# One block for all engines, expert blocks that two experts share, numbers read by rows, and an output copied before its last rows are scattered

## The chip, the cores and the metric

One NeuronCore of a Trainium2 chip runs the whole layer in one launch. The metric is the device time of one execution in microseconds (us), the median of the runs shown. Profiles are of one execution. Engines are called TensorE (PE in the rows, PEld its weight loads), VectorE (DVE), ScalarE (ACT), GpSimd (POOL) and SyncE (SP).

## The reference, cut to what matters

A graph layer over 1250 nodes of 512 values and 40000 edges, then a mixture of experts on the nodes. Only the end of it is changed in substance:

```
xn = layernorm(x)
x = x + gnn(xn, src, dst, edge_attr_20, edge_weight, edge_attr_3) + linear_attention(xn)
z = layernorm(x)                              # 1250 x 512
logits = z @ router_w.T                       # 8 experts
topk_vals, topk_idx = top_k(logits, 2)
topk_w = softmax(topk_vals)
# for each node and each of its 2 experts e, with weight w:
g = z @ w_gate[e];  u = z @ w_up[e]           # 512 -> 1024
x = x + w * ((silu(g) * u) @ w_down[e])       # 1024 -> 512
```

Everything is float32. 1250 nodes with two experts each give 2500 (node, expert) pairs.

## The kernel before

The program goes through stages, each written as one instruction stream per engine with semaphores between them.

**Front.** Edges are sorted into tiles by GpSimd's indirect DMAs (line 411, one column of 128 edges each) while the other engines make the edges' filters, the node table and the attention. Numbers of tiles and groups that the later stages use as addresses are put into one-partition rows (`st_tile`, `st_group`, `perm`) and read by `value_load`, one number at a time, into registers of SP, ACT and DVE.

**Edge loop.** A pass is six steps of four tiles. For each tile TensorE makes a filter (line 1178, 128 x 512), VectorE multiplies it with gathered node rows (lines 1150 and 1152), and TensorE adds up (lines 1186 and 1191): four products, each on 32 of the array's 128 columns, write the four quarters of one bank's partitions. ScalarE seeds banks with a bias (line 1112), copies the turned hidden values (line 1106), and at the end of each step reads one number (line 1116) and copies the step's sums to SBUF (line 1119).

**Sums and nodes.** After the edge loop the block of instructions is closed (`first_blocks.close()`, line 1229): all engines meet there. A second block subtracts neighbouring groups on VectorE (line 1254), turns them on TensorE and places them. A third block (lines 1321 to 1533) makes the two node layers, the residual sum, the normalised rows `z`, writes both to DRAM (`out_sums`, called `acc` in the code, and `z_rows`), makes logits, and routes. The routing is a string of small VectorE operations, nearly each of them followed by a wait for its own end (`link(...)`): the two largest logits, a count of pairs per expert, the first block of each expert (`starts`), and a slot for each pair (`slots`). Each expert's pairs fill whole blocks of `BLK` = 128 slots of their own; what is left of its last block is padded with dump rows.

**Experts.** A fourth block. GpSimd scatters (node, weight) into a slot list by 20 indirect DMAs (`enter`, line 1586). The node numbers of blocks 0 and 1 are found early by one-hot products, those of later blocks are read back from the slot list (`ids`). Per block of 128 slots: GpSimd gathers 128 rows of `z` (line 1591), VectorE turns them by 16 transposes of 32-row strips (line 1695) into `zN` and copies it to `zT` (line 1689). TensorE then makes the hidden values turned, with the expert's weights as the stationary operand and `zT` as the moving one, 128 columns at a time, and goes on to the product with `w_down` two slices behind:

```
for m in range(HM):                                     # 8 slices of 128 hidden values
    pe.wait_ge(hid_slots, b * HM + (m + 1))
    for w, o in ((wgate, 0), (wup, BLK)):
        for j in range(DJ):                             # 4; line 1656
            matmul(GU[m % 2][:, o:o + BLK], w[u][:, j, m * P:(m + 1) * P], zT[:, j, :])
    if m >= 2:
        down(m - 2)                                     # line 1648: hid[:, m] x wdown, 128 x 512
```

ScalarE applies SiLU to each slice (line 1673), VectorE multiplies it by the up half (line 1741); ScalarE copies the block's result from PSUM (`yraw`, line 1676), VectorE scales it (`gate`, line 1728), and GpSimd adds its rows to `out_sums` by an accumulating indirect DMA (`give`, line 1596). Weights of 6.3 MB per expert stand in two buffers; SP loads expert e + 2 into the buffer of e when the last block of e has been multiplied (`y_mm`, line 1576). A register loop of TensorE runs over the blocks of each expert; its ends are read by `value_load` (lines 1638 and 1639). After the last block, its rows are added to `out_sums`, then ScalarE's queue copies `out_sums` to the output in one DMA of 2.5 MB (line 1679).

## Time and profile before

| | |
|---|---|
| runs | 1619.48, 1625.81 and 3113.41 us; median 1625.81 |
| profiled execution | 1625.64 us, span 1623.9 us in the trace |
| granted TensorE clock, mean | 0.939 of full speed |
| busy share of the span | PE 88%, DVE 58%, POOL 47%, ACT 40% |
| edge loop | about 466 to 1000 us of the span |
| sums, node layers, routing | 1000 to 1094 us |
| experts | 1094 us to the end |

The span is what the trace covers; 1.7 us of the execution lie outside it. The time of 3113.41 us stands alone and is taken for a disturbed run.

### The profile page before, as it was taken

The page shows a single profiled execution, that of the slowest core. Times are in us where ns is not written, and L with a number is a line of the kernel's source. Part 1 is how long each engine was busy: PE and PEld are TensorE (multiplying, and loading weights), DVE is VectorE, ACT ScalarE, POOL GpSimd, SP SyncE. Part 2 cuts the span into 40 slices and gives each one's busy share as a digit, 9 for nine tenths or more (in the row PEclk, how much of TensorE's full clock was granted, in tenths as well). Part 3 has the DMA queues.
Part 4 walks back from the last instruction along what each step waited for, and adds up shares of the span by engine and source line. Part 5 has one row for each costly group of instructions (what it writes and reads, how often), then busy time and mean ns, then how long its engine had stood idle before and what let it go on. Part 6 is the DMA issues. An engine that isn't in the chain of part 4 may idle for free. (4 is left out here: it accounts for less than half of the span.)

```text
span 1623.9 us, 29618 instructions
## 1 busy us (share of the span) xinstructions
PE 1430.3 (88%) x8535; PEld 874.5 (54%) x8536; DVE 943.4 (58%) x2354; ACT 649.4 (40%) x1226; POOL 766.1 (47%) x783
## 2 busy tenths in 40 slices
PE   6466998677679999999999997767999999999995
PEld 4243543343334444444444444566787877877784
DVE  8745766578557777777777776553333333333332
ACT  2364555544346666666666664520111111111110
POOL 3777777777755665565665653006111111111111
PEclk8777999989889999999999998867999999999998
DMA  4874333333288888888888888721155154255113
GB/s 147 335 243 149 111 115 118 116 112 106 102 265 251 247 252 246 252 248 246 249 248 249 251 237 203 275 108 15 35 173 179 23 179 118 89 181 181 26 20 82
DMA packets 130911, 275.35 MB, mean 170 GB/s; under 512 B 21286, under 2 KB 68090, under 8 KB 129906
## 3 DMA queue, kind: packets, MB, share of 16 engines
q0 software_dynamic: 50432, 151.03, 31.3%
q1 hardware_dynamic: 80354, 121.25, 22.6%
q10 hardware_dynamic: 80, 2.56, 0.5%
q8 instruction: 17, 0.28, 0.1%
q14 instruction: 28, 0.23, 0.0%
HBM read 211.81 MB, written 65.50 MB: 171 GB/s over the span
## 5 line engine op out<-in xcount | busy, mean ns | idle before, releaser
L1082 POOL DMA_INDIRECT shared<-node_table,shared x343 | 325.2, 948 | 222.3 <-DVE msg L1150 131.4
L1656 PEld LDWEIGHTS psum<-zT,shared 128*128 128x128 f32 x2944 | 350.3, 193 | 85.9 <-issue 70.5
L1656 PE MATMUL psum<-zT,shared 128*128 128x128 f32 x2944 | 356.1, 277 | 14.0 <-DVE zT L1689 9.4
L411 POOL DMA_INDIRECT edge_list<-rec,place x313 | 316.1, 1010 | 99.4 <-issue 95.2
L1152 DVE TENSOR_TENSOR msg<-shared,psum 128x768 f32<-128x768 f32 x339 | 320.3, 945 | 0.0
L1178 PE MATMUL psum<-wf,hT 128*128 128x512 f32 x678 | 316.2, 609 | 1.4 <-ACT psum L1112 1.3
L1112 ACT COPY psum<-bias 128x512 f32<-128x512 f32 x343 | 202.1, 590 | 205.0 <-DVE msg L1152 188.7
L1150 DVE TENSOR_TENSOR msg<-shared,psum 128x256 f32<-128x256 f32 x339 | 140.4, 414 | 146.3 <-PE psum L1178 144.1
L1673 ACT ACTIVATE sg<-psum 128x128 f32<-128x128 f32 x184 | 51.1, 278 | 394.1 <-PE psum L1656 394.1
L1178 PEld LDWEIGHTS psum<-wf,hT 128*128 128x128 f32 x678 | 122.7, 191 | 159.8 <-issue 144.9
L1741 DVE TENSOR_TENSOR hid<-sg,psum 128x128 f32<-128x128 f32 x184 | 50.7, 286 | 264.8 <-ACT sg L1673 264.1
L1648 PE MATMUL psum<-shared,hid 128*128 128x512 f32 x368 | 180.8, 593 | 0.0
L1596 POOL DMA_INDIRECT out_sums<-yo,to x23 | 37.7, 1637 | 297.5 <-DVE yo L1728 297.5
L428 PE MATMUL psum<-wf,fT 128*128 128x512 f32 (+1 forms) x158 | 96.1, 693 | 86.3 <-DVE rec L755 85.5
L1191 PE MATMUL psum<-msg,shared 128*32 128x256 f32 x2016 | 124.2, 379 | 0.0
L1695 DVE STREAM_TRANSPOSE zN<-zb 32x128 f32<-32x128 f32 x384 | 116.1, 302 | 9.0 <-DMA zb<-z_rows,first_ids 3.5
L1191 PEld LDWEIGHTS psum<-msg,shared 128*32 128x32 f32 x2016 | 65.5, 110 | 79.1 <-issue 50.3
L1119 ACT COPY shared<-psum 128x1024 f32 x84 | 85.0, 1012 | 16.7 <-issue 16.4
L1186 PE MATMUL psum<-msg,shared 128*32 128x512 f32 x672 | 89.5, 605 | 0.0
L624 ACT ACTIVATE soft<-psum 128x512 f32<-128x512 f32 (+1 forms) x79 | 46.4, 587 | 107.7 <-PE psum L428 97.2
L428 PEld LDWEIGHTS psum<-wf,fT 128*128 128x128 f32 (+1 forms) x158 | 27.6, 209 | 113.3 <-issue 108.0
L1586 POOL DMA_INDIRECT slot_list<-pair,slots x20 | 24.3, 1214 | 105.5 <-issue 105.5
(280 smaller groups left out, 1498.9 us busy)
## 6 DMA issues: line engine op xcount, KB each, us to landing
shared<-edge_list SPq DMA_DIRECT2D x356, 130.0 KB
shared<-in_L_ffn_w_gate SPq DMA_DIRECT2D x8, 2048.0 KB, 7.9
shared<-in_L_ffn_w_up SPq DMA_DIRECT2D x8, 2048.0 KB, 12.6
shared<-in_L_ffn_w_down SPq DMA_DIRECT2D x8, 2048.0 KB, 17.4
shared<-node_table,shared POOLq DMA_INDIRECT x343
edge_list<-rec,place POOLq DMA_INDIRECT x313, 2.6
raw<-in_records SPq DMA_DIRECT2D x19, 256.0 KB, 3.4
xrow<-in_x SPq DMA_DIRECT2D x10, 250.0 KB
```

The costliest lines, as they stand in the source:

```text
L411: nc.gpsimd.indirect_dma_start(out=edge_list, out_offset=bass.IndirectOffsetOnAxis(ap=place[:n_, c:c + 1].bitcast(U32), axis=0), in_=rec[: ...
L428: nc.tensor.matmul(HP[u % 2][:, 0:k_ * P // W], fT[:k_, g % 2, u % FG, :], wf1[:k_, 0:k_ * P // W], start=True, stop=True).then_inc(quad_m ...
L1082: nc.gpsimd.indirect_dma_start(out=gat[:, k % G, :], out_offset=None, in_=table, in_offset=bass.IndirectOffsetOnAxis(ap=ix, axis=0)).then_ ...
L1112: nc.scalar.copy(WP[k % TS][:], bias[:]).then_inc(seeded, 1)
L1150: nc.vector.tensor_tensor(m[:, 0:8:7, :], g[:, 0:P].unsqueeze(1).to_broadcast([P, 2, P]), w[:, 0:2 * P].rearrange("p (a f) -> p a f", a=2) ...
L1152: nc.vector.tensor_tensor(m[:, 1:7, :].rearrange("p (a i) f -> p a i f", a=2), g[:, P:D].rearrange("p (i f) -> p i f", i=3).unsqueeze(1).t ...
L1178: nc.tensor.matmul(WP[k % TS][:], hT[:, (k // TS) % 2, (k % TS) * P:(k % TS + 1) * P], wf2[:], start=False, stop=True, skip_group_check=Tr ...
L1186: nc.tensor.matmul(SUMS[j * W:(j + 1) * W, 0:4 * P], er[:, u, j, RO:RO + W], msg[:, (u % 2) * TS + j, 0:4, :].rearrange("p c f -> p (c f)" ...
L1191: ins = nc.tensor.matmul(SUMS[j * W:(j + 1) * W, 4 * P:8 * P].rearrange("w (c f) -> w c f", f=P)[:, 0:v + 1:v, :], er[:, u, j, RO + v * W: ...
L1648: ins = nc.tensor.matmul(bank[4][:], hid[:, m, :], wdown[u][:, m, :], start=(m == 0), stop=(m == HM - 1))
L1656: ins = nc.tensor.matmul(GU[m % 2][:, o:o + BLK], w[u][:, j, m * P:(m + 1) * P], zT[:, j, :], start=(j == 0), stop=(j == DJ - 1))
L1695: ins = nc.vector.transpose(zN[q * W:(q + 1) * W, :, i * W:(i + 1) * W], zb[i * W:(i + 1) * W, :].rearrange("t (j p) -> t j p", j=DJ)[:, : ...
```

## The change

1. **One block.** The four blocks of instructions become one (`blocks`, closed at the very end). In place of the meetings stand waits for what each engine needs: `sums_read` ahead of the subtraction on VectorE, `placed_a` to `w_scaled` ahead of the node layers on TensorE, `edges_over` on ScalarE, `agg_turned` on SP, `routed` (1: `starts` is written, 2: the weights of the pairs are) ahead of the experts, and the DMAs' semaphores `z_out` and `acc_in` ahead of GpSimd's first gather.
2. **Shared expert blocks.** Pairs are laid out in halves of 64 slots. Between two neighbouring experts lie one or two blocks whose low half belongs to the first and whose high half to the second. Each expert has at least one block alone. `starts` holds 15 runs of blocks: alone, shared, alone, and so on. In a shared block each product is two, with 64 slots each: `zT[:, j, lo:hi]` is now the stationary operand, and the weights (512 columns at a time) are the moving one, in all blocks. The hidden values therefore come out untransposed, [slot, hidden], and TensorE turns them (`turn_hidden`, 4 transposes per half of the hidden values) before the down product; ScalarE copies the turned values to SBUF (`hidT`). SiLU and the multiplication work on 128 x 512 twice per block where they worked on 128 x 128 eight times. On VectorE the scaling of the block before and the transposes of the next block's rows now stand ahead of the two multiplications.
3. **Rows of numbers.** `read_row` reads several neighbouring numbers into registers by one call: ScalarE's six groups at the head of a pass, SP's four tiles of a step, TensorE's five run ends per pair of experts, and the offsets in the front.
4. **The output.** In the last block GpSimd gathers the sums of the last block's rows (`sums_in`) once all earlier additions have landed; SP then copies `out_sums` to the output; the last block's rows are scaled and added on VectorE to `sums_in` and scattered into the output once that copy has landed (`stored`).

The core of the diff (indentation cut):

```diff
+HALF = BLK // 2
+NBLK = 2 * N // BLK + 3 * EX + 2
...
+def read_row(eng, row, min_val, max_val):
+    return nc.values_load_multi_w_load_instructions(row, engines=(eng.engine,), min_val=min_val, max_val=max_val)[1]
...
-        def store_sums(st):
-            b = act.value_load(st_group[0:1, bass.ds(st, 1)], min_val=0, max_val=NG - 1)
+        def store_sums(st, b):
...
         with act.Fori(0, n) as it:
+            groups = read_row(act, st_group[:].rearrange("p i u -> p (i u)")[:, bass.ds(it * 8, NU)], 0, NG - 1)
...
-    first_blocks.close()
-    with nc.Block() as block:
+    if True:
...
+    wait_alone(sp, summed, n * NU + 2)
+    wait_alone(sp, made, n * (2 * NS) + 2 * LEAD)
+    sp.sem_inc(edges_over, 1)
...
+    wait_alone(dve, sums_read, n_passes(dve) * NU + 1)
...
+        sp.wait_ge(agg_turned, NG)
...
+        pe.wait_ge(placed_a, NG)
+        pe.wait_ge(placed_b, NG - BY_ACT)
+        pe.wait_ge(placed_c, BY_ACT)
+        pe.wait_ge(w_scaled, 1)
...
-        link(nc.vector.tensor_tensor_scan(start_f[:, 1:], cnt_f[:], zero80[:, 0:EX], 0.0, ALU.add, ALU.max))
-        link(nc.vector.scalar_tensor_tensor(off_e[:], start_f[:, 0:EX], float(BLK), before[:, 0:NC_ * EX:NC_], ALU.mult, ALU.subtract))
-        nc.vector.tensor_copy(starts[:], start_f[0:1, :])
+        link(nc.vector.tensor_tensor_scan(low[:], cnt_f[:], zero80[:, 0:EX], 0.0, ALU.add, ALU.max))
+        link(nc.vector.tensor_copy(cnt_i[:], low[:]))
+        link(nc.vector.tensor_scalar(cnt_i[:], cnt_i[:], 1, None, ALU.bitwise_and))
+        nc.vector.tensor_scalar(share[:, EX:], cnt_i[:, EX - 1:], -1.0, None, ALU.mult)
+        nc.vector.tensor_scalar(runs[:, :, 1], cnt_i[:], -1.0, 2.0, ALU.mult, ALU.add)
+        link(nc.vector.tensor_scalar(share[:, 1:EX], cnt_i[:, 0:EX - 1], -1.0, 2.0, ALU.mult, ALU.add))
+        link(nc.vector.tensor_tensor(cnt_f[:], cnt_f[:], share[:, 0:EX], ALU.subtract))
+        link(nc.vector.tensor_tensor(cnt_f[:], cnt_f[:], share[:, 1:], ALU.subtract))
+        link(nc.vector.tensor_scalar(runs[:, :, 0], cnt_f[:], 0.5, 1.0, ALU.mult, ALU.max))
+        link(nc.vector.tensor_tensor_scan(start_f[:, 1:], runs[:].rearrange("p e k -> p (e k)"), zero80[:, 0:2 * EX], 0.0, ALU.add, ALU.max))
+        nc.vector.tensor_copy(starts[:], start_f[0:1, :]).then_inc(routed, 1)
+        nc.vector.tensor_scalar(low[:], share[:, 0:EX], 1.0, None, ALU.subtract)
+        link(nc.vector.scalar_tensor_tensor(high[:], runs[:, :, 0], 2.0, share[:, 0:EX], ALU.mult, ALU.add))
+        nc.vector.tensor_scalar(high[:], high[:], 1.0, None, ALU.add)
+        nc.vector.scalar_tensor_tensor(off_e[:], share[:, 0:EX], -0.5, start_f[:, 0:2 * EX:2], ALU.mult, ALU.add)
         dve.wait_ge(p_mm2, 2)
         by_c = lambda a: a.rearrange("p (e c) -> p c e", c=NC_)
         link(nc.vector.tensor_tensor(pos[:CR], by_c(bank[7][:CR, 0:NC_ * EX]), by_c(before[:CR, 0:NC_ * EX]), ALU.add))
-        link(nc.vector.tensor_tensor(pos[:CR], pos[:CR], off_e[:CR, :].unsqueeze(1).to_broadcast(R_), ALU.add))
+        each = lambda a: a.unsqueeze(1).to_broadcast(R_)
+        link(nc.vector.tensor_tensor(pos[:CR], pos[:CR], each(before[:CR, 0:NC_ * EX:NC_]), ALU.subtract))
+        nc.vector.scalar_tensor_tensor(pos_2[:CR], each(off_e[:CR, :]), float(BLK), pos[:CR], ALU.mult, ALU.add)
+        nc.vector.scalar_tensor_tensor(t1[:CR], pos[:CR], 1.0 / HALF, each(low[:CR, :]), ALU.mult, ALU.is_lt)
+        link(nc.vector.scalar_tensor_tensor(t2[:CR], pos[:CR], 1.0 / HALF, each(high[:CR, :]), ALU.mult, ALU.is_ge))
+        link(nc.vector.tensor_tensor(t2[:CR], t2[:CR], t1[:CR], ALU.subtract))
+        link(nc.vector.scalar_tensor_tensor(pos[:CR], t2[:CR], float(HALF), pos_2[:CR], ALU.mult, ALU.add))
...
+    eng.wait_ge(routed, STARTS)
+    return eng.value_load(starts[0:1, LAST_RUN:LAST_RUN + 1], min_val=LAST_RUN, max_val=NBLK)
...
+            end = sp.value_load(starts[0:1, bass.ds(e2 * 4 + (2 * u + 2), 1)], min_val=1, max_val=NBLK)
...
+    sp.wait_ge(last_in, 16)
+    flat = lambda a: a.rearrange("n d -> (n d)").rearrange("(a b) -> a b", a=80)
+    sp.dma_start(flat(out), flat(acc[0:N, :])).then_inc(stored, 16)
+    sp.wait_ge(stored, 16)
...
+    pool.wait_ge(routed, PAIRS)
     enter(0, 2)
+    for u in range(ZB):
+        pool.wait_ge(z_out[u], 16 * len(range(u, NC_, ZB)))
+    pool.wait_ge(acc_in, 16 * NC_)
...
+    pool.dma_start(last_to[:], slot_list[bass.ds(nb * BLK - BLK, BLK), :]).then_inc(to_in, 16)
+    wait_alone(pool, to_in, nb * 16)
     wait_alone(pool, y_out, nb * 16 + (LISTED - 16))
-    pool.dma_start(to[:], slot_list[bass.ds(nb * BLK - BLK, BLK), :]).then_inc(to_in, 16)
-    wait_alone(pool, to_in, nb * 16)
-    give(nb + 1)
+    nc.gpsimd.indirect_dma_start(out=sums_in[:], out_offset=None, in_=acc,
+                                 in_offset=bass.IndirectOffsetOnAxis(ap=last_to[:, 0:1].bitcast(U32), axis=0)).then_inc(last_in, 16)
+    wait_alone(pool, gated, nb + 1)
+    pool.wait_ge(stored, 16)
+    nc.gpsimd.indirect_dma_start(out=out, out_offset=bass.IndirectOffsetOnAxis(ap=last_to[:, 0:1].bitcast(U32), axis=0),
+                                 in_=yo[:], in_offset=None, bounds_check=N - 1, oob_is_err=False).then_inc(last_out, 16)
+    pool.wait_ge(last_out, 16)
...
+    def run_blocks(first, end, parts):
+        with pe.Fori(first, end) as b:
+            def hidden(dest, w, h_):
+                for j in range(DJ):
+                    for lo, hi, u in parts:
+                        ins = nc.tensor.matmul(dest[lo:hi, :], zT[:, j, lo:hi], w[u][:, j, h_ * D:(h_ + 1) * D],
+                                               start=(j == 0), stop=(j == DJ - 1), skip_group_check=True)
+                ins.then_inc(gu_mm, 1)
+            def turn_hidden(h_):
+                pe.wait_ge(hid_done, b * 2 + (h_ + 1))
+                for q in range(DJ):
+                    ins = nc.tensor.transpose(TURNED[h_][:, q * BLK:(q + 1) * BLK], hid[:, h_, q * P:(q + 1) * P], ident)
+                ins.then_inc(hid_turned, 1)
+            def down(m):
+                for lo, hi, u in parts:
+                    ins = nc.tensor.matmul(Y[lo:hi, :], hidT[:, m, lo:hi], wdown[u][:, m, :],
+                                           start=(m == 0), stop=(m == HM - 1), skip_group_check=True)
+                if m == HM - 1:
+                    ins.then_inc(y_mm, 1)
+            pe.wait_ge(zt_done, b + 1)
+            hidden(GATE[0], wgate, 0)
+            hidden(UP[0], wup, 0)
+            hidden(GATE[1], wgate, 1)
+            turn_hidden(0)
+            hidden(UP[1], wup, 1)
+            pe.wait_ge(hid_copied, b * 2 + 1)
+            pe.wait_ge(y_bank, b + 1)
+            for m in range(HM // 2 - 1):
+                down(m)
+            turn_hidden(1)
+            down(HM // 2 - 1)
+            pe.wait_ge(hid_copied, b * 2 + 2)
+            for m in range(HM // 2, HM):
+                down(m)
+    def alone(u):
+        return [(0, BLK, u)]
+    def beside(u):
+        return [(0, HALF, u), (HALF, BLK, 1 - u)]
+    pe.wait_ge(w_in_s[0], 48)
+    with pe.Fori(0, EX // 2 - 1) as e2:
+        at = read_row(pe, starts[0:1, bass.ds(e2 * 4, 5)], 0, NBLK)
         for u in range(2):
-            first = pe.value_load(starts[0:1, bass.ds(e2 * 2 + u, 1)], min_val=0, max_val=NBLK)
-            end = pe.value_load(starts[0:1, bass.ds(e2 * 2 + (u + 1), 1)], min_val=1, max_val=NBLK)
-            wait_alone(pe, w_in_s[u], e2 * 48 + 48)
-            with pe.Fori(first, end) as b:
-                pe.wait_ge(zt_done, b + 1)
-                def down(m):
-                    pe.wait_ge(hid_slots, b * HM + (m + 3))
-                    if m == 0:
-                        pe.wait_ge(y_bank, b + 1)
-                    ins = nc.tensor.matmul(bank[4][:], hid[:, m, :], wdown[u][:, m, :], start=(m == 0), stop=(m == HM - 1))
-                    if m == HM - 1:
-                        ins.then_inc(y_mm, 1)
-                for m in range(HM):
-                    pe.wait_ge(hid_slots, b * HM + (m + 1))
-                    for w, o in ((wgate, 0), (wup, BLK)):
-                        for j in range(DJ):
-                            ins = nc.tensor.matmul(GU[m % 2][:, o:o + BLK], w[u][:, j, m * P:(m + 1) * P], zT[:, j, :],
-                                                   start=(j == 0), stop=(j == DJ - 1))
-                    ins.then_inc(gu_mm, 1)
-                    if m >= 2:
-                        down(m - 2)
-                for m in (HM - 2, HM - 1):
-                    down(m)
+            run_blocks(at[2 * u], at[2 * u + 1], alone(u))
+            wait_alone(pe, w_in_s[1 - u], e2 * 48 + 48 * (u + 1))
+            run_blocks(at[2 * u + 1], at[2 * u + 2], beside(u))
+    at = read_row(pe, starts[0:1, LAST_RUN - 3:LAST_RUN + 1], 0, NBLK)
+    run_blocks(at[0], at[1], alone(0))
+    pe.wait_ge(w_in_s[1], 48 * EX // 2)
+    run_blocks(at[1], at[2], beside(0))
+    run_blocks(at[2], at[3], alone(1))
...
-        for m in range(HM):
-            act.wait_ge(gu_mm, b * HM + (m + 1))
-            nc.scalar.activation(sg[:, m % 4, :], GU[m % 2][:, 0:BLK], ACT.Silu).then_inc(silu_done, 1)
+        for h_ in range(2):
+            act.wait_ge(gu_mm, b * 4 + (2 * h_ + 1))
+            nc.scalar.activation(sg[:, h_, :], GATE[h_][:], ACT.Silu).then_inc(silu_done, 1)
+            act.wait_ge(hid_turned, b * 2 + (h_ + 1))
+            nc.scalar.copy(hidT[:, h_ * DJ:(h_ + 1) * DJ, :], TURNED[h_][:].rearrange("p (q n) -> p q n", q=DJ)).then_inc(hid_copied, 1)
         act.wait_ge(y_mm, b + 1)
         act.wait_ge(gated, b + 1)
         nc.scalar.copy(yraw[:], bank[4][:]).then_inc(y_bank, 1)
-    wait_alone(act, y_out, nb * 16 + LISTED)
-    flat = lambda a: a.rearrange("n d -> (n d)").rearrange("(a b) -> a b", a=80)
-    act.dma_start(flat(out), flat(acc[0:N, :])).then_inc(stored, 16)
-    act.wait_ge(stored, 16)
...
     def block_(b, last):
-        for m in range(HM):
-            if m == HM - 1:
-                dve.wait_ge(gu_mm, b * HM + HM)
-                copy_turned(b + 3)
-            if m == TURN_M:
-                turn(b * 16 + 32)
-            if m == GATE_AT and last is not None:
-                gate(last)
-            dve.wait_ge(silu_done, b * HM + (m + 1))
-            nc.vector.tensor_tensor(hid[:, m, :], sg[:, m % 4, :], GU[m % 2][:, BLK:2 * BLK], ALU.mult).then_inc(hid_slots, 1)
+        if last is not None:
+            gate(last)
+        dve.wait_ge(zt_done, b + 1)
+        turn(b * 16 + 32)
+        for h_ in range(2):
+            dve.wait_ge(silu_done, b * 2 + (h_ + 1))
+            dve.wait_ge(gu_mm, b * 4 + (2 * h_ + 2))
+            nc.vector.tensor_tensor(hid[:, h_, :], sg[:, h_, :], UP[h_][:], ALU.mult).then_inc(hid_done, 1)
+        copy_turned(b + 3)
     block_(0, None)
     with dve.Fori(1, nb) as b:
         block_(b, b - 1)
-    gate(nb - 1)
+    dve.wait_ge(y_bank, nb + 1)
+    dve.wait_ge(last_in, 16)
+    nc.vector.scalar_tensor_tensor(yo[:], yraw[:], last_to[:, 1:2], sums_in[:], ALU.mult, ALU.add).then_inc(gated, 1)
```

The weights of the shared blocks are waited for ahead of the shared run, and SP's load into a buffer waits for the end of the shared run that last uses it.

## Rows read from the trace of the kernel before

**Rows 1.** Stages, core 0: us; busy us and instructions per engine; granted clock, DMA share, GB/s.
```profile
600.00:1000.00 400.00, 397.80 (x2766) 179.55 (x2764) 305.19 (x501) 246.68 (x377) 235.24 (x249) 1.00 0.83 245
```
**Rows 2.** Costliest groups: count; busy us, mean ns; idle before, what ended it.
```profile
L411 POOL DMA_INDIRECT edge_list<-rec,place x313 | 316.1, 1010 | 99.4 <-issue 95.2
...
L1648 PE MATMUL psum<-shared,hid 128*128 128x512 f32 x368 | 180.8, 593 | 0.0
```
**Rows 3.** Timeline of TensorE, one step of the edge loop: start us, us, instruction.
```profile
803.89 0.60 PE L1173 MATMUL psum<-const,shared 128*128 128x128 f32 x4
804.42 1.06 PE L1186 MATMUL psum<-msg,shared 128*32 128x512 f32 x8
805.31 1.48 PE L1191 MATMUL psum<-msg,shared 128*32 128x256 f32 x24
806.72 1.55 PE L1178 MATMUL psum<-wf,hT 128*128 128x512 f32 x3
```
**Rows 4.** Timeline of ScalarE in that step, its seed after the sums' copy.
```profile
809.39 0.59 ACT L1112 COPY psum<-bias 128x512 f32<-128x512 f32 x1 [1.19 <-DVE msg L1152]
```
**Rows 5.** Instructions of line 1116: duration ns min/median/max.
```profile
L1116 ACTq TENSOR_LOAD <-st_group x84: 272/278/296, 469.3 to 999.1; - x84
```
**Rows 6.** Timeline from the edge loop to the sums.
```profile
999.79 1.01 ACT L1119 COPY shared<-psum 128x1024 f32 x1 [0.17 <-issue]
1005.84 3.50 DVE L1254 TENSOR_TENSOR shared<-shared 128x1024 f32<-128x1024 f32 x3 [6.85 <-PEq L1229]
```
**Rows 7.** Timeline of VectorE in the routing, and its first instruction of the experts.
```profile
1090.42 0.17 DVE L1521 SCALAR_TENSOR_TENSOR off_e<-start_f,before 128x8 f32<-128x8 f32 x1
1090.63 0.16 DVE L1522 CAST starts<-start_f 1x9 int32<-1x9 f32 x1
1090.71 0.27 DVE L1525 TENSOR_TENSOR scratch<-psum,before 125x80 f32<-125x80 f32 x1
1091.01 0.24 DVE L1526 TENSOR_TENSOR scratch<-scratch,off_e 125x80 f32<-125x80 f32 x1
...
1093.96 0.18 DVE L1712 TENSOR_SCALAR slot_f<-slot_f 125x20 f32<-125x20 f32 x1 [1.26 <-PEq L1321]
```
**Rows 8.** Timeline of the first expert block: rows turned, first products.
```profile
1102.74 5.05 DVE L1695 STREAM_TRANSPOSE zN<-zb 32x128 f32<-32x128 f32 x16 [3.55 <-DMA zb<-z_rows,first_ids]
...
1108.38 8.09 PE L1656 MATMUL psum<-zT,shared 128*128 128x128 f32 x48 [9.38 <-DVE zT L1689]
```
**Rows 9.** Chain of work that ended last, in time: start us, us, what.
```profile
1135.59 3.27 DMA zb<-z_rows,ids
...
1203.60 1.78 PE psum L1656 x16
...
1216.04 2.58 PE psum L1648 x6
1218.62 5.36 PE psum L1656 x48
...
1239.86 0.93 issue
```
**Rows 10.** Timeline of SP after the third expert's last block: last of three weight loads.
```profile
1241.30 0.37 SPq L1576 DMA_DIRECT2D shared<-in_L_ffn_w_down  x1
```
**Rows 11.** Timeline of the end: copy of the last block, its scaling, its addition.
```profile
1606.30 0.59 ACT L1676 COPY yraw<-psum 128x512 f32<-128x512 f32 x1 [2.30 <-PE psum L1648]
1607.11 0.49 DVE L1728 TENSOR_SCALAR yo<-yraw,to 128x512 f32<-128x512 f32 x1 [2.69 <-ACT yraw L1676]
1608.41 1.62 POOL L1596 DMA_INDIRECT out_sums<-yo,to  x1 [4.52 <-DVE yo L1728]
```
**Rows 12.** DMA issues from 1090 us on: count, KB each, median us to landing.
```profile
shared<-in_L_ffn_w_down SPq DMA_DIRECT2D x6, 2048.0 KB, 17.3
out_x<-out_sums ACTq DMA_DIRECT2D x1, 2500.0 KB, 10.2
...
out_sums<-yo,to POOLq DMA_INDIRECT x23, 4.9
```

## Prediction of the time after, made before the change was run

> **What bounds the kernel now.** I read the stages first, then the costliest groups, then the timeline at each seam between stages, then the chain of waits at the end. The front hangs on GpSimd: its 313 scatters of edges take 1010 ns each with about 0.30 us between them, put down to issue and not to a wait [rows 2]. The edge loop hangs on TensorE, busy 397.8 of 400 us at full clock [rows 1]. The seams are meetings of all engines: ScalarE ends the last sums at 1000.80, VectorE goes on at 1005.84 [rows 6]; after the routing VectorE stands 1.26 us [rows 7]. The experts hang on TensorE again: the chain there is nothing but its two products, and a block starts 21.24 us after the one before [rows 9]. The 368 records of the down product, 16 per block, make 23 blocks [rows 2]. From the first product at 1108.38 [rows 8] to the last at about 1606.3 [rows 11] that is 497.9 us. Behind it lie 17.6 us to the span's end at 1623.9: copy, scaling, the rows' addition, and a 10.2 us copy of all sums to the output [rows 11, 12]. The sum is made against the profiled execution, 1625.64 us, of which 1623.9 are span; the median of the runs is 1625.81, so both are the same for this purpose.
>
> **Rows of numbers.** Nothing. In the front VectorE and ScalarE read numbers beside GpSimd's scatters, which go on as before [rows 2]. In the edge loop ScalarE reads one number per step in 278 ns [rows 5] and then stands 1.19 us for a message of VectorE [rows 4], so a read that goes away is not missed by TensorE [rows 1]. Cost, if the cover fails: no row shows a read of six numbers. It takes between 0.28 us (one read) and six times that, 1.7 us; the first lies inside the 1.19 us, the second exceeds it by 0.5 us in each of 14 passes, 7 us in all. I take the first, as the row is one read of one call. SP's reads run steps ahead.
>
> **The seams.** At the first one VectorE now waits for ScalarE's copy alone. A wait from ScalarE to VectorE costs 0.22 us (1606.89 to 1607.11, [rows 11]), so 5.04 - 0.22 = **4.8 us go**. What is late next is the same work, shifted. The second seam ends with copies of ScalarE that stay; I take 0 (ends: 0 and the 1.26 us of the third). The third goes but for a step of about 0.1 us: **1.2 us go**. GpSimd's new waits for the written `z` rows stand ahead of its first gather, behind which 18 scatters are queued; that gather waits longer for the node numbers anyway.
>
> **Routing.** The new layout adds 12 small VectorE operations and 5 wide ones. A small one followed by its own wait takes 0.21 us, one without 0.08 us, a wide one with it 0.30 us [rows 7]. Of the small, eight wait (1.7) and four don't (0.3); one that waited no longer does (-0.1); of the wide, three wait (0.9) and two lie between 0.08 and 0.30 us (0.3). Together **+3.1 us**, all on the path to the first gather; ends 2.7 and 3.5.
>
> **Number of blocks.** Evaluated on its inputs, the router of the reference gives the experts 305, 307, 319, 347, 334, 226, 317 and 345 pairs. In blocks of 128 that is 3+3+3+3+3+2+3+3 = 23, as in the trace. In halves of 64 it is 5, 5, 5, 6, 6, 4, 5, 6 = 42, and by the rule of the diff 12 blocks alone and 1+2+1+1+1+1+2 = 9 shared: **21**.
>
> **A block alone.** Six records of the down product take 2.58 us, 0.43 each [rows 9]. Gate and up were 64 products of 128 columns, 16 records in 1.78 us, 14.2 us per block [rows 9]; they become 16 of 512 columns, 32 records, 13.8 us. The down product stays 16 records, 6.9 us. Together 20.6 us. New are eight transposes; four took 0.53 us from their start to that of the next product [rows 3], of which some 0.1 belongs to the change of shape behind them, so 0.43 + 0.43 = 0.9 us. After the second four, ScalarE must copy 128 x 512 (0.59 us [rows 11], and some 0.3 for the ends and waits) beside one slice of the down product, 0.86 us: 0.1 to 0.5 us stays open, I take 0.2. Sum **21.7 us**. VectorE's order is safe: scaling (0.5) and transposes (5.05 [rows 8]) of the next block begin about 0.9 us after a block's start and end at 6.5; the first multiplication needs the up half at 6.9 and is done at 7.8 at most, and TensorE wants it after its third group, at 10.3. The cover is 2.5 us; beyond that, each microsecond that the gathered rows come late is one of TensorE's.
>
> **A shared block.** Each product is two on 64 columns each. In the edge loop four products on 32 columns each, 8 records of 512 columns, were over after 0.89 us, where one after the other they would take 3.4 [rows 3]: two record times of 0.43. So I count the two halves as one product. Columns are cut differently for the transposes, twice there and back: 0.1 us on the way there and 1.41 - 1.28 = 0.13 back (24 records of half the length, four at a time) [rows 3]; twice 0.23 makes **22.2 us**. The page "TensorEngine Tiling" of the Trainium skill (Overview, Key Properties) states that changing the tiling mode drains the engine. The 0.23 us of the edge loop agree that something is lost. If each change cost the whole 0.16 us by which a record of 593 ns outlasts its 0.43 [rows 2, 9], a shared block would take 22.4 us, 2 us more in the sum.
>
> **The stage.** 12 x 21.7 + 9 x 22.2 = 460.2 us. The first block is still slow at its start: 48 records took 8.09 us there and 5.36 later [rows 8, 9], +2.7. Block 2's rows landed at 1138.86 [rows 9]; with 5.05 us of transposes and a multiplication the first hidden half of block 1 is ready at about 1144.8, where TensorE wants it at 1108.4 + 24.4 + 10.3 = 1143.1: +1.7. Between loops 0.93 us of issue stood once per pair of experts [rows 9]. There are now 15 loops and 20 passages, but four down slices (3.4 us) are queued behind a block's last wait, where it was one. I take 0.2 us each, 4 us; ends 0 and 0.93 each, 18.6 us. Sum 468.6, against 497.9: **29.3 us go**.
>
> **Weights.** With one block alone (experts 1, 2, 5 and 6), the next weights have one block's time. The last of the three loads is issued 1.44 us after the last product and takes 17.3 [rows 9, 10, 12]: 18.7 us against 21.7. Hidden, with 3 us to spare.
>
> **The end.** In the last block: scaling of the block before at 1.4 us, addition issued 0.8 later, landed after 4.9 [rows 11, 12], at 7.1; the gather of the sums 3.3 [rows 9] and a wait, 11; the copy 10.2 and its issue, 22. The last rows are ready for GpSimd at 21.7 + 0.6 + 0.2 + 0.7 + 0.8 = 24. So the copy is hidden by 2 us. After the last product stay ScalarE's copy 0.6, a wait 0.2, one VectorE operation 0.5 to 0.95 (0.7), GpSimd's 0.8, a scatter that lands after 3.3 (as the gather) to 4.9 (as the addition), 4.4 taken, and 0.4 to the end: 7.1 instead of 17.6, **10.5 us go** (9.8 to 11.8).
>
> **Sum.** -4.8 - 1.2 + 3.1 - 29.3 - 10.5 = -42.7; 1625.6 - 42.7 = **1583 us**.
>
> **The rivals.**
> *The halves do not overlap.* If two products on 64 columns run one after the other, each of 9 shared blocks pays another 20.6 us, +185: 1768 us, slower. The change is lost from 4.7 us per shared block on. Against it speaks the overlap on four strips [rows 3]; for it, that strips of 64 columns with two different weight buffers occur nowhere before. Chance 0.07.
> *They overlap in part.* At four fifths of full overlap a shared block pays 5.2 us, +46: 1629 us, no change. Chance 0.05. On this, "TensorE: Matmul & The Clock Gate" of the Trainium skill (Measured speedup vs the span model) reports 2.38 times for three column tiles, about four fifths; the edge loop's 0.89 us against an ideal 0.86 do not agree with it.
> *Passages between loops or late weights.* 0.93 us at each of 20 passages gives +14.6, 1598 us; weights that take 24 us instead of 18.7 are 2.3 late four times, 1592 us. Chance 0.13 together.
> *The copy is not hidden.* If the sums come 5 us later, the scatter waits 3 us: 1586 us. Chance 0.08. It would still be faster.
>
> **How the numbers follow.** The forecast has 0.65. Two per cent, about what a measurement here can tell from no change, is 32.5 us, or 1593. Faster holds the forecast, the unhidden copy and 0.04 of the third rival: 0.77. Within 2% lie the rest of that (0.09) and the partial overlap: 0.14. Slower: 0.09, the first rival and 0.02 for what I have not seen. The range: down by the passages (4), the stall of block 1 and the scatter (3), and a baseline that may be some 5 us lower, as the run of 1619.48 shows: 1570. Up by the passages at their upper end and the late weights: 1600.
>
> **What would show it.** VectorE's first subtraction about 1 us or less after ScalarE's last sums. 21 blocks, 12 at about 21.7 us and 9 at 22.2 from start to start. In the shared ones, the two halves' records starting in pairs. No wait of TensorE for the weights or for a multiplication, except in block 1. SP's copy to the output issued about 11 us into the last block and landed before VectorE's last operation. The forecast is wrong if the shared blocks are much longer than the others, if waits for VectorE stand ahead of the turned hidden values in every block, or if TensorE pauses at each new loop.

## The result, and the profile after

The changed kernel took **1583.4 us** (median of 8 runs, 1580.5 to 1588.3), the kernel before beside it 1626.7: a ratio of **0.9745 [0.9724, 0.9767]**. The forecast was 1583. A second set of runs gave 1584.4 and 0.9748 [0.9734, 0.9761]. The profiled execution took 1583.3 us, 1581.6 of them span, against a span of 1623.9 before: 42.3 us less. By the medians it is 43.3 us less in the first set and 40.1 in the second (1624.5 to 1584.4).

First the engines over the whole span, then the costliest groups of the expert stage (count; busy us, mean ns; idle before and what ended it).

```profile
PE 1401.0 (89%) x6831; PEld 656.5 (42%) x6832; DVE 916.4 (58%) x2194; ACT 638.9 (40%) x1124; POOL 757.8 (48%) x776
...
L1706 PE MATMUL psum<-shared,zT 128*64 128x512 f32 (+1 forms) x960 | 299.8, 598 | 9.6 <-DVE zT L1779 9.3
...
L1718 PE MATMUL psum<-shared,hidT 128*64 128x512 f32 (+1 forms) x480 | 152.6, 596 | 0.0
```

480 records of the down product are 12 blocks with 16 and 9 with 32, as forecast. (A mean of 598 ns per record says nothing of overlap: the shared blocks' records run two at a time.) TensorE keeps its share of the span (88% before) and has less to do: 1401.0 us busy, 1430.3 before.

**The block.** One plain and one shared block on TensorE's timeline (start us, us, instruction; "128*64" is a product on half of the columns):

```profile
1131.77 10.46 PE L1706 MATMUL psum<-shared,zT 128*128 128x512 f32 x24
1144.57 0.66 PE L1713 MATMUL psum<-const,hid 128*128 128x128 f32 x4 [2.34 <-DVE hid L1828]
...
1155.98 10.52 PE L1706 MATMUL psum<-shared,zT 128*64 128x512 f32 x48
1166.43 0.66 PE L1713 MATMUL psum<-const,hid 128*128 128x128 f32 x4
1167.02 3.65 PE L1706 MATMUL psum<-shared,zT 128*64 128x512 f32 x16
1170.50 2.74 PE L1718 MATMUL psum<-shared,hidT 128*64 128x512 f32 x12
1173.18 0.66 PE L1713 MATMUL psum<-const,hid 128*128 128x128 f32 x4
1173.76 4.51 PE L1718 MATMUL psum<-shared,hidT 128*64 128x512 f32 x20
1178.21 4.13 PE L1706 MATMUL psum<-shared,zT 128*128 128x512 f32 x9
```

48 records on halves take 10.52 us, 24 whole ones 10.46: the halves overlap fully. The 2.34 us are the stall of block 1: TensorE waits there for a multiplication of VectorE. The lengths of the blocks are read best from ScalarE's copy at each block's end. The last five:

```profile
1485.20 0.59 ACT L1772 COPY yraw<-psum 128x512 f32<-128x512 f32 x1 [3.79 <-PE psum L1718]
...
1507.77 0.59 ACT L1772 COPY yraw<-psum 128x512 f32<-128x512 f32 x1 [3.87 <-PE psum L1718]
...
1529.84 0.59 ACT L1772 COPY yraw<-psum 128x512 f32<-128x512 f32 x1 [3.87 <-PE psum L1718]
...
1551.59 0.59 ACT L1772 COPY yraw<-psum 128x512 f32<-128x512 f32 x1 [3.79 <-PE psum L1718]
...
1573.15 0.59 ACT L1772 COPY yraw<-psum 128x512 f32<-128x512 f32 x1 [3.79 <-PE psum L1718]
```

Shared, shared, alone, alone: 22.57, 22.07, 21.75, 21.56 us. Over the whole stage there are only these lengths: **21.56** for a block alone behind another, **22.24** for a shared one behind one alone, **22.07** for a shared one behind a shared one, **21.75** for one alone behind a shared one. The 22.57 holds 0.33 us of waiting for weights:

```profile
1485.43 10.52 PE L1706 MATMUL psum<-shared,zT 128*64 128x512 f32 x48 [0.27 <-DMA shared<-in_L_ffn_w_down]
```

From the first product on, the first two blocks took 48.72 together, where two blocks of 21.56 would take 43.12.

**The seam and the routing**, the answer to [rows 6, 7], and with them the first gather of the edge loop:

```profile
457.89 0.99 POOL L1094 DMA_INDIRECT shared<-node_table,shared  x1 [6.03 <-DMA shared<-edge_list]
...
1002.73 1.01 ACT L1130 COPY shared<-psum 128x1024 f32 x1
...
1003.89 3.50 DVE L1268 TENSOR_TENSOR shared<-shared 128x1024 f32<-128x1024 f32 x3 [1.72 <-ACT shared L1130]
...
1093.02 0.18 DVE L1802 TENSOR_SCALAR slot_f<-slot_f 125x20 f32<-125x20 f32 x1 [0.51 <-DVE pair L1577]
```

VectorE goes on 0.15 us after ScalarE's end, where it took 5.04. Behind the routing it stands 0.51 us, on a step of its own, where it stood 1.26. **The end**, the answer to [rows 11, 12]:

```profile
1562.90 0.62 SPq L1627 DMA_DIRECT2D out_x<-out_sums  x1
...
1573.77 0.75 DVE L1836 SCALAR_TENSOR_TENSOR yo<-yraw,last_to,sums_in 128x512 f32<-128x512 f32 x1 [6.98 <-ACT yraw L1772]
1575.45 1.01 POOL L1681 DMA_INDIRECT out_x<-yo,last_to  x1 [14.79 <-DVE yo L1836]
```

and of its DMA issues (count, KB each, median us to landing):

```profile
shared<-in_L_ffn_w_down SPq DMA_DIRECT2D x8, 2048.0 KB, 19.8
...
out_x<-out_sums SPq DMA_DIRECT2D x1, 2500.0 KB, 10.7
```

The copy of all sums starts 11.5 us into the last block and is there 0.2 us ahead of VectorE's last operation (1562.90 + 10.7 = 1573.6). GpSimd starts the scatter 0.93 us after that operation, as it did before with 0.81 [rows 11]: it waits for the rows, not for the copy, which has landed 1.85 us before. From the scatter's start to the end are 6.15 us.

The two profiles side by side, each stretch with the forecast for it:

| stretch | forecast, us | measured, us |
|---|---|---|
| front and edge loop, to ScalarE's last sums (1000.80, now 1003.74) | 0 | +2.9 |
| first seam | -4.8 | -4.9 |
| sums and node layers, with the second seam | 0 (0 to -1.26) | -1.2 |
| routing | +3.1 | +3.0 |
| third seam | -1.2 | -0.75 |
| first tokens, first rows | 0 | -0.1 |
| expert stage (497.9, now 465.8) | -29.3 | -32.1 |
| end (17.6, now 8.45) | -10.5 | -9.1 |
| sum | -42.7 | -42.3 |

The row of the sums and node layers is no measure of the second seam: from VectorE's first subtraction to the first operation on the logits it is 79.12 us before and 77.89 now, but between 77.56 and 79.51 in the profiles of the experiments, whose code is the changed kernel's there (but for the meetings of e4, with 77.88).

### The profile page after: what moved, and what is told of

Read it like the earlier page. It is cut to its first block, busy times and chain, and to the rows that moved or that the text cites. A ratio compares the mean times of both kernels' runs of the same rounds, so it can differ in the third digit from the quotient of the medians.

```text
span 1581.6 us, 24763 instructions
## 1 busy us (share of the span) xinstructions
PE 1401.0 (89%) x6831; PEld 656.5 (42%) x6832; DVE 916.4 (58%) x2194; ACT 638.9 (40%) x1124; POOL 757.8 (48%) x776
## 3 DMA queue, kind: packets, MB, share of 16 engines
q1 hardware_dynamic: 80434, 123.84, 23.7%
## 4 chain that ended last, share of the span: by engine, by line
PE 63%; POOL 20%; issue 7%; DMA 4%; DVE 4%; ACT 1%; SPq 0%; DVEq 0%; POOLq 0%; ACTq 0%
PE psum L1190 19%; POOL edge_list L423 19%; PE psum L1706 16%; PE psum L1718 8%; PE psum L1203 7%; PE psum L1198 5%; PE psum L1185 2%; DMA shared<-in_L_ffn_w_down 1%; PE psum L1713 1%; POOL slot_list L1638 1%; PE psum L1368 1%; DMA z_rows<-z 1%; DMA shared<-node_table,shared 1%; PE psum L1369 1%; DVE zN L1785 1%
## 5 line engine op out<-in xcount | busy, mean ns | idle before, releaser
L1706 PE MATMUL psum<-shared,zT 128*64 128x512 f32 (+1 forms) x960 | 299.8, 598 | 9.6 <-DVE zT L1779 9.3
L1706 PEld LDWEIGHTS psum<-shared,zT 128*64 128x64 f32 (+1 forms) x960 | 112.5, 159 | 179.2 <-issue 169.7
L440 PE MATMUL psum<-wf,fT 128*128 128x512 f32 (+1 forms) x158 | 99.3, 715 | 84.5 <-DVE rec L767 81.3
L1718 PE MATMUL psum<-shared,hidT 128*64 128x512 f32 (+1 forms) x480 | 152.6, 596 | 0.0
L1648 POOL DMA_INDIRECT out_sums<-yo,to x20 | 32.7, 1635 | 229.7 <-DVE yo L1818 215.7
L1769 ACT COPY hidT<-psum 128x512 f32<-128x512 f32 x42 | 24.6, 586 | 260.0 <-PE psum L1713 260.0
L1828 DVE TENSOR_TENSOR hid<-sg,psum 128x512 f32<-128x512 f32 x42 | 28.9, 688 | 154.8 <-PE psum L1706 154.7
L1785 DVE STREAM_TRANSPOSE zN<-zb 32x128 f32<-32x128 f32 x352 | 106.4, 302 | 14.7 <-DMA zb<-z_rows,first_ids 7.3
L1818 DVE TENSOR_SCALAR yo<-yraw,to 128x512 f32<-128x512 f32 x20 | 9.8, 488 | 148.0 <-ACT yraw L1772 138.4
L1718 PEld LDWEIGHTS psum<-shared,hidT 128*64 128x64 f32 (+1 forms) x480 | 54.4, 158 | 79.7 <-issue 66.8
## 6 DMA issues: line engine op xcount, KB each, us to landing
shared<-in_L_ffn_w_down SPq DMA_DIRECT2D x8, 2048.0 KB, 19.8
```

The lines of the kernel that those rows point to most:

```text
L440: nc.tensor.matmul(HP[u % 2][:, 0:k_ * P // W], fT[:k_, g % 2, u % FG, :], wf1[:k_, 0:k_ * P // W], start=True, stop=True).then_inc(quad_m ...
L1706: ins = nc.tensor.matmul(dest[lo:hi, :], zT[:, j, lo:hi], w[u][:, j, h_ * D:(h_ + 1) * D], start=(j == 0), stop=(j == DJ - 1), skip_group_ ...
L1718: ins = nc.tensor.matmul(Y[lo:hi, :], hidT[:, m, lo:hi], wdown[u][:, m, :], start=(m == 0), stop=(m == HM - 1), skip_group_check=True)
L1785: ins = nc.vector.transpose(zN[q * W:(q + 1) * W, :, i * W:(i + 1) * W], zb[i * W:(i + 1) * W, :].rearrange("t (j p) -> t j p", j=DJ)[:, : ...
```

## The experiments

The edits are against the changed kernel; indentation is cut, `...` stands for what is left out, and the comments in the edit of e7 are added. Profiled executions of one code differ in the front (see e0), so lengths are compared from the first expert product on, or from a block's copy to the next, wherever the front isn't the question. From the first product to the end the changed kernel takes 474.2 us (e0: 473.95).

**e0, the changed kernel again.**

> The changed kernel once more, unedited, beside its variants on one chip: 1583 us, ratio to the kernel before 0.974. Its profile is asked about the front: the steady grid of the edge loop stood 4 us later in the changed kernel's first profile than in that of before, which no edit explains. If that is the run (GpSimd's scatters took longer by chance), the grid moves by some us from profile to profile of the same code; if the changed code does it, it stands at 473.8 us again.

1584.37 us, 0.9748 [0.9734, 0.9761]. The first gather of the edge loop stands at 460.04 here, at 457.89 in the first profile, and in the other variants whose front is the same code between 452.78 and 457.46; before it was 453.94. So the front moves by more than 2.9 us from run to run of the same code. The loop behind it hardly changes: 545.85 us from that gather to ScalarE's last sums in the first profile, 546.86 before, 545.0 to 547.5 in the others. Nothing shows the +2.9 us to be a cost of the change; one profile of the kernel before is too little to exclude a smaller one.

**e9, both experts' products on one half.** The rows of the high half are left out in shared blocks.

```diff
-return [(0, HALF, u), (HALF, BLK, 1 - u)]
+return [(0, HALF, u), (0, HALF, 1 - u)]
```

> In the shared blocks both experts' products go to the low half of the columns, so the rows of the high half are not computed there: the same number of products of the same size, in the same order and with the same two weight buffers, but never on two halves. It prices the first rival of the forecast. Theory (two products on 64 columns overlap because they stand on different halves, and a half alone takes a full record): nine shared blocks pay 20.6 us each, +185: 1768 us, 42.7 us for a shared block. Rival (products on 64 columns are short by themselves): 1583 us.

1766.1 us (one run). A shared block between shared ones takes 42.66 us. On TensorE's timeline:

```profile
1153.62 20.81 PE L1706 MATMUL psum<-shared,zT 128*64 128x512 f32 x48
1174.37 0.66 PE L1713 MATMUL psum<-const,hid 128*128 128x128 f32 x4
1174.95 7.08 PE L1706 MATMUL psum<-shared,zT 128*64 128x512 f32 x16
```

20.81 us for the same 48 records that take 10.52 on two halves. So products on 64 columns are not short by themselves. The overlap on different halves is the change's whole case: without it the kernel is 183 us slower.

**e1, the halves one after the other.**

```diff
-for j in range(DJ):
-    for lo, hi, u in parts:
+for lo, hi, u in parts:
+    for j in range(DJ):
```

(the same for the down product's slices).

> In the shared blocks each product group goes first through the low half (four or eight slices of 64 columns with one expert's weights), then through the high half, instead of slice by slice in turn. The same products, the same count. Theory (two products overlap because neighbours in TensorE's queue stand on different halves): nothing overlaps but at the junctions, so nine shared blocks pay up to 20.6 us each less some 3 us for the junctions, +158 to +185: 1741 to 1768 us. Rival (two products on 64 columns take half the time wherever they stand, or the queue finds the other half by itself): 1583 us.

1629.84 us, 1.0021 [1.0007, 1.0035], which neither theory expected. A shared block takes 27.8 us behind one alone (22.24 when the halves alternate) and 25.95 behind a shared one (22.07): 5.5 and 3.9 more, where no overlap at all costs 20.6. The starts tell why:

```profile
1158.03 12.52 PE L1706 MATMUL psum<-shared,zT 128*64 128x512 f32 x48
1170.48 0.66 PE L1713 MATMUL psum<-const,hid 128*128 128x128 f32 x4
1171.07 4.13 PE L1706 MATMUL psum<-shared,zT 128*64 128x512 f32 x13
1174.61 0.64 PE L1719 MATMUL psum<-shared,hidT 128*64 128x512 f32 x1
1175.04 0.59 PE L1706 MATMUL psum<-shared,zT 128*64 128x512 f32 x1
1175.09 0.59 PE L1719 MATMUL psum<-shared,hidT 128*64 128x512 f32 x1
```

The down product's low half (L1719, from 1174.61) starts while the up product's high half (L1706), which stands ahead of it in the program, still has three records to go: TensorE runs the other half ahead of program order. Its weight loads, from the start of the block's 48 gate and up records, show how far:

```profile
1158.51 0.14 PEld L1706 LDWEIGHTS psum<-shared,zT 128*64 128x64 f32 x1 [0.29 <-issue]
1158.94 0.14 PEld L1706 LDWEIGHTS psum<-shared,zT 128*64 128x64 f32 x1 [0.29 <-issue]
1159.37 0.14 PEld L1706 LDWEIGHTS psum<-shared,zT 128*64 128x64 f32 x1 [0.29 <-issue]
1159.80 0.19 PEld L1706 LDWEIGHTS psum<-shared,zT 128*64 128x64 f32 x3 [0.29 <-issue]
1160.23 0.19 PEld L1706 LDWEIGHTS psum<-shared,zT 128*64 128x64 f32 x2 [0.23 <-issue]
```

At first (the first three lines) one load comes per record time of 0.43 us; from 1159.80 on it is three, two, two and one in turn, eight in four record times, as many as with full overlap (1161.15 and 1162.92 are the next single ones). So the high half of a group starts while the low half still has records to go, and the next group's low half while that high half has. "TensorE: Matmul & The Clock Gate" of the Trainium skill (Part 3, The mechanism) states that products start and end strictly in program order; for products on different column halves these rows show otherwise. The loss lies at the ends of each stretch between two turns of the hidden values, where one half runs with nothing beside it: four record times at the start (1158.03 to 1159.80) bring loads of one half alone, and the last loads come one at a time again (1168.24, 1168.67, 1169.10, 1169.53). The three stretches of this block take 12.45, 7.92 and 6.21 us to the start of what follows, where they take 10.45, 6.16 and 4.45 in the changed kernel: 2.0, 1.8 and 1.8 more, the 5.5. Both theories fell. The other half is found a few records ahead, so alternating by slice gets all of the overlap, and runs of up to eight records some three quarters to four fifths of it in these blocks (1 - 5.5 / 20.6, 1 - 3.9 / 20.6).

**e6, all blocks in two halves.**

```diff
-return [(0, BLK, u)]
+return [(0, HALF, u), (HALF, BLK, u)]
```

> The changed kernel with its 12 blocks alone also cut in two halves of 64 columns, both with the same expert's weights: 21 blocks of twice the instructions. Theory (what a shared block costs over a plain one is the change of the column cut at the transposes, four times in a block, some 0.13 us each): 12 x 0.5 = +6.0, 1589.5 us, with every block at about 22.06 from start to start. Rival (the 0.5 us come from the two experts' weights or from where the shared blocks stand, by a loop's end): 1583 us.

1586.26 us, 0.9773 [0.9751, 0.9794]. Every block behind the second takes 22.07 or 22.08 us (one 22.22), with one expert's weights or two, at a loop's border or within. So it is the cut that costs 0.51 us, not two experts. From the first product to the end it is 476.9, only 2.7 above the changed kernel: the borders' 0.17 and 0.19 us are gone with the mixture (2.5 us in all). Those belong to the change of the columns' division as well, not to the entry into another loop. That the cost lies at the changes, and not in the halves' products, is left to e8.

**e8, the hidden values turned on halves too**, in the shared blocks.

```diff
+for lo, hi, _ in parts:
+    ins = nc.tensor.matmul(TURNED[h_][lo:hi, q * BLK:(q + 1) * BLK],
+                           hid[:, h_, q * P + lo:q * P + hi], ident, ...)
```

> In the shared blocks alone, the hidden values are turned by products with the identity on halves of 64 columns, like everything else there, in place of four transposes on all 128 columns: 16 records of 128 columns, in pairs, for each four records. A test of a cost, not a better version. Theory (a shared block outlasts a plain one by 0.51 us because the column cut changes four times in it, and another 0.17 to 0.19 us are paid at each border between the two kinds): the changes inside go, and eight slots of about 0.107 us (a quarter of 0.43) stand for four, twice: 22.07 - 0.51 + 0.86 = 22.4 us for a block between shared blocks, +3 us in all, 1586. Rival (the 0.51 us are lost by the halves' products themselves, whatever stands between them): 22.07 + 0.86 = 22.9 us, +7.7 in all, 1591. The length of gate, up and down alone between their turns tells it as well.

1584.27 us, 0.9746 [0.9713, 0.978], too wide to tell 3 us. The block tells it: a shared one behind a shared one takes 22.39 us, for 22.4 by the theory and 22.9 by the rival.

```profile
1165.49 1.04 PE L1717 MATMUL psum<-const,hid 128*64 128x128 f32 x16
1166.36 3.60 PE L1706 MATMUL psum<-shared,zT 128*64 128x512 f32 x16
```

The turn takes 0.87 us to the next product's start (0.59 with transposes, 0.43 in a plain block). The 0.51 us are four changes of the column cut, 0.13 each on average. "TensorEngine Tiling (Array Packing)" of the Trainium skill (Key Properties) has a change of mode drain the engine; that each change loses time, 0.13 us inside a block here, agrees with it, and no run shows the draining itself.

**e3, no sharing.** Whole blocks of 128, 23 alone; the routing's constants and TensorE's loops are changed.

```diff
-run_blocks(at[2 * u + 1], at[2 * u + 2], beside(u))
```

> The changed kernel with its new block (products of 512 columns, turned hidden values, new end, no meetings), but no expert shares a block: 23 blocks alone, on whole 128 rows. The routing issues the same number of operations, with other constants. Theory (the gain of the stage is the number of blocks, the new block itself is no faster than the old): 2 x 21.56 us more, less 9 x 0.5 for the shared blocks that become plain ones, +38.6: 1622 us, 4 to 5 below the kernel before. Rival (the new block is what gains, sharing is a wash): 1583 to 1590 us.

1617.05 us, 0.9953 [0.9936, 0.9969]. From the first product to the end 510.0 us, +35.8. Every block behind the second takes 21.56 us in it, across all eight loops. Two blocks fewer save 43.1 us; shared blocks give back 9 x 0.51 + 7 x (0.17 + 0.19) + 0.3 = 7.4 of them. (The first two blocks are 0.5 us shorter in this profile and the end 0.65 longer, which nearly cancels.) The expectation had left out the borders. By the ratios e3 is 33 us slower than e0. The stage's gain is the number of blocks; the new block alone is 0.3 us longer than the old one of 21.24.

**e4, the meetings back.**

```diff
-if True:
+with nc.Block() as block:
```

(at the sums, the node layers and the experts).

> The changed kernel with its three meetings of all engines put back, everything else kept. Theory: the first costs 4.9 us (5.04 against 0.15), the third 0.75, the second between 0 and 1.26: together 5.6 to 6.9, 1589 to 1590 us. Rival (an engine that goes on early only waits later for the same thing, such as TensorE for the node numbers): 1583 us. The profile is to show the seam of about 5 us at VectorE's first subtraction.

1587.97 us, 0.9781 [0.9767, 0.9795], against 0.9748 for e0 in the same set: +5.4. From ScalarE's last sums to the first product 109.13 us instead of 103.63, +5.5.

```profile
1003.32 1.01 ACT L1130 COPY shared<-psum 128x1024 f32 x1
...
1009.39 3.50 DVE L1269 TENSOR_TENSOR shared<-shared 128x1024 f32<-128x1024 f32 x3 [6.63 <-PEq L1241]
```

5.06 us again at the first seam. Behind the routing VectorE stands 0.99 instead of 0.51, and 0.1 us lies in the first tokens and rows behind that: these make up the +5.5. At the second seam no cost is seen: from the first subtraction to the first operation on the logits e4 takes 77.88 us, the changed kernel 77.89. (TensorE's first node product comes 6.50 us after the start of its last group of transposes instead of 5.64; that is gone by then.) So the rival is out for the first and the third meeting, and not for the second.

**e2, the old end.**

```diff
-sp.wait_ge(last_in, 16)
+wait_alone(sp, y_out, nb * 16 + LISTED)
...
+give(nb + 1)
```

> The changed kernel with the old end: the last block's rows are added to the sums, and all sums are copied behind that. Theory (the copy is hidden in the last block, worth 9.1 us by the two profiles, 17.6 against 8.5 behind the last product): 1592.5 us. By the forecast's own term, 10.5 us: 1594. Rival (the scatter and its wait cost as much as they save, and the end gained by the blocks alone): 1583 to 1586 us.

1592.16 us, 0.9794 [0.9781, 0.9808], +7.5 by the ratios, +7.8 by the medians. By the profile the last copy of ScalarE starts 17.8 us before the end (8.45):

```profile
1573.22 0.58 ACT L1767 COPY yraw<-psum 128x512 f32<-128x512 f32 x1 [3.79 <-PE psum L1713]
...
1575.35 1.62 POOL L1649 DMA_INDIRECT out_sums<-yo,to  x1 [15.38 <-DVE yo L1813]
1580.27 0.62 SPq L1628 DMA_DIRECT2D out_x<-out_sums  x1
```

The end is worth 7.5 to 9.3 us, nearer the theory than the forecast's 10.5.

**e5, numbers read one at a time.**

```diff
-return nc.values_load_multi_w_load_instructions(row, engines=(eng.engine,), ...)[1]
+return [eng.value_load(row[:, i:i + 1], ...) for i in range(row.shape[-1])]
```

> The changed kernel with every row of numbers read one number at a time again (ScalarE's group numbers are still read at the start of a pass of six steps, the six one after the other). Theory (TensorE bounds the loop and the reads lie beside it): 1583 us, no more than 1 us off; six reads of 278 ns take 1.7 us at the head of each of 14 passes, and ScalarE's slack there is 1.19 us, so up to 0.5 us a pass, 7 us in all, if that slack is all there is: 1590. Rival (a row read is itself dearer than single ones, so undoing it gains): below 1582.

1582.48 us, 0.9738 [0.9719, 0.9757]: no difference. The edge loop takes 546.05 us instead of 545.85. Only TensorE's five reads at two of the loops over pairs of experts show: blocks of 22.78 and 22.76 us where 21.75 and 21.75 stood, 1.0 us each. ScalarE had more than its 1.19 us of slack, or the reads lay in it; which, no run shows.

One more thing in this profile is seen without the edit too. Block 1 takes 26.67 us here, 24.13 in the changed kernel. TensorE stands longer ahead of it, and its granted clock falls behind that wait (us; busy us and instructions per engine; granted clock, DMA share, GB/s; the second stretch is the changed kernel's):

```profile
1140.32 0.83 PE L1713 MATMUL psum<-const,hid 128*128 128x128 f32 x4 [3.20 <-DVE hid L1828]
...
1140.00:1146.00 6.00, 5.68 (x13) 2.79 (x14) 0.27 (x1) 1.08 (x2) 2.13 (x3) 0.72 0.15 43
```
```profile
1144.00:1150.00 6.00, 5.43 (x16) 2.78 (x17) 1.54 (x3) 1.08 (x2) 2.14 (x3) 1.00 0.14 31
```

e1 and e2 show it as well, after waits of 3.36 and 3.20 us, with blocks of 26.83 and 26.67. In the seven other profiles with this stall, the changed kernel's among them, the wait is 1.6 to 2.9 us, the clock stays at 1.00 (2.4 GHz), and block 1 takes 23.7 to 24.7 us. The first two blocks together take 48.2 to 50.2 us, so this stall is a place where runs of the changed kernel differ.

**e7, three additions.** Five idle products while TensorE waits for the first rows; block 1 multiplies its first half ahead of the transposes of the next rows; gate and up weights are asked for at the end of the up product.

```diff
+for i in range(5):
+    nc.tensor.matmul(Y, ident, wgate[0][:, 0, 0:D], start=True, stop=True)
...
+block_(1, 0, True)   # turn() between the two multiplications
...
+wait_alone(sp, gu_mm, end * 4)   # ahead of gate and up; y_mm ahead of down
```

> Three additions to the changed kernel: five idle products on TensorE while it waits for the first block's rows (their results are written over), block 1's transposes of the next rows put between its two multiplications, and the gate and up weights of the next expert asked for as soon as those products end, not after the down products. Theory: the first block is 2.8 us over the others because of the clock, block 1 stalls 2.3 us for VectorE, and late weights cost some 1 us in all: 1577 us. Rival (the idle products don't raise the clock in time, or the block is long for another reason; rows that come late stall another block): 1583 us. If the idle products are too long they push the first product back: 1585 us.

**1576.52 us, 0.9712 [0.9694, 0.973]**, 5.9 us below e0 by the ratios. TensorE's first block and the ends of the first two:

```profile
1095.87 7.36 PE L1750 MATMUL psum<-shared,const 128*128 128x512 f32 x10
...
1105.43 10.57 PE L1709 MATMUL psum<-shared,zT 128*128 128x512 f32 x24 [2.19 <-DVE zT L1784]
...
1127.29 0.59 ACT L1777 COPY yraw<-psum 128x512 f32<-128x512 f32 x1 [3.79 <-PE psum L1721]
...
1148.85 0.59 ACT L1777 COPY yraw<-psum 128x512 f32<-128x512 f32 x1 [3.79 <-PE psum L1721]
```

The first gate and up records take 10.57 us (13.30 before the idle products), block 1 takes 21.56; both surpluses are gone, 5.3 us. The stretches of the changed kernel and of this one (us; busy us and instructions per engine; granted clock, DMA share, GB/s):

```profile
1107.00:1112.00 5.00, 4.63 (x6) 2.05 (x7) 1.26 (x5) 0.00 (x0) 3.45 (x4) 0.50 0.20 53
```
```profile
1107.00:1112.00 5.00, 5.00 (x13) 2.13 (x13) 2.71 (x9) 0.60 (x1) 4.09 (x4) 1.00 0.30 57
```

The clock is at 0.50 (1.2 GHz) after 9 us of standing still, at 1.00 (2.4 GHz) behind the idle products. No block waits for weights any more in this profile.

**e10, the wait for the last rows on SP** (with e7's additions).

```diff
-pool.wait_ge(last_out, 16)
+sp.wait_ge(last_out, 16)
```

> The kernel with the three additions (idle products, block 1's order, early gate and up weights), and the wait for the last scattered rows taken from GpSimd to SP. In the changed kernel the scatter is started at 1575.45, its packets run between 1576.9 and 1577.8 and it is put down as landed 2.6 us after its start, at 1578.05, but the span ends at 1581.6: 3.5 us for nothing that the profile shows, where 0.4 stood behind the old copy (1613.28 + 10.2 against 1623.9). Theory (GpSimd itself needs that time between its own transfer's landing and its end, or notices late): with SP waiting, the end follows the landing by some 0.4 us, -3 us: 1573.5 us against 1576.5 for the same kernel with the wait on GpSimd. Rival (the program's end waits for GpSimd's transfers to be closed whoever looks at them): 1576.5, and 6.1 us from the scatter's start to the end.

**1575.0 us, 0.969 [0.9676, 0.9704]**, the lowest median here; the interval overlaps that of e7, so the profile has to tell. From the scatter's start (1570.32) to the end (1574.7) it is 4.4 us, where nine profiles with GpSimd waiting have 6.1 to 6.2 (e7 6.11) and e3 has 6.8: 1.7 us go when SP waits in GpSimd's place. Landing is put down 2.6 us after the start in both, so 1.8 us stay unexplained, between both theories.

## Why the prediction was right, and where it was not

The sum was right to 0.4 us, but four terms missed by more than 1 us and cancelled: the front (+2.9), the sums and node layers (-1.2), the expert stage (-2.8) and the end (+1.4). What was forecast rightly is what bounds the kernel, the overlap and the two lengths of a block; that the total came within 0.4 us is luck.

- **What bounds the kernel.** As said. TensorE's products are the chain of the stage; the first seam gave back its 4.9 us, and e4 takes them again.
- **Overlap of the halves.** Right: 10.52 us for 48 records on halves, 10.46 for 24 whole ones, and e9 shows what the first rival would have cost (forecast 1768, measured 1766). The second rival, four fifths of full overlap, did not come in this order of the products; another order of the same products comes out near its price (e1: 1629.84 for 1629).
- **A shared block.** 22.2 forecast, 22.07 and 22.24 measured. The term was right in kind, four changes of the cut (e6, e8), and nearly in size, 0.13 each.
- **A block alone.** 21.7 forecast, 21.56 measured: of the 0.2 us kept for the wait behind the second transposes some 0.1 is there (ten records of the down product in 4.39 us, against 10 x 0.43).
- **Passages.** The step failed in its cause. 4 us for 20 passages were forecast as the price of new loops. Going on from one loop to the next costs nothing where the columns stay divided as they were (e3: 21.56 us across all loops; e6: 22.07 throughout). What stood there are 14 changes of the cut, 0.17 or 0.19 us, 2.5 us, which the forecast had not counted. That the size came near is luck. The 0.93 us of issue that the forecast went by [rows 9] come back as 0.97 in e5, where TensorE reads its numbers one at a time: they go with the reads, not with the loop.
- **The start of the stage.** 2.7 us for the clock and 1.7 for block 1 were forecast; 2.7 (13.30 against 10.57) and 2.6 were measured, and e7 takes both away. The second was under-sized, and it is no fixed cost: block 1 is 1.7 to 5.3 us longer than the plain blocks of its run in the profiles that have the stall (e5).
- **Weights.** The step failed: "3 us to spare". The down weights take 19.8 us in the median (20.43 in the case that waits) where 17.3 was read from before [rows 12]; with 1.45 us to the issue that is 21.9 us against a block of 21.75. It cost 0.33 us in this profile, but there is no margin; in e8 TensorE waits 0.53 us for such a load ahead of another block. Why these loads got slower is open. One candidate is in the traces: VectorE's scaling now stands first in a block, so GpSimd's addition to the sums starts 1.9 us behind the first of the three loads (1180.45 against 1178.58), where it started 13.1 behind it (1188.82 against 1175.72). No run moves the addition alone.
- **Seams and routing.** The third seam gave 0.75, not 1.2: a step of 0.51 remains where some 0.1 was forecast, and e4 takes back 0.48. The second was set at 0, and e4 shows nothing else; the -1.2 of that stretch lies within what runs of one code differ by. Routing +3.0 for +3.1.
- **Rows of numbers.** Nothing was forecast, and e5 shows nothing in the edge loop.
- **The end.** The copy is hidden by about what was forecast, 2 us: it is there at 1573.6, the scatter starts at 1575.45. The mis-sized term is the scatter, 6.15 us to the end instead of 4.8; 1.7 us of it go in e10, where SP waits for it.
- **Front.** Set at 0, it came out at +2.9 in the pair of profiles, within what runs of one code differ by (e0). Without it and without the -1.2 above, the change's own part would be some 44 us by the two profiles; the medians say 43.3 and 40.1.

## What to carry to other kernels

Rows that two small groups leave unused in a tile can be shared: two products on 64 columns each, with different weights, cost one whole product here if they alternate slice by slice in the queue, and the price was 0.13 to 0.19 us per change of the column cut. Count how many whole steps are saved (43.1 us here) before the smaller prices, and check which covers have no margin: the weight loads had none. Where TensorE stood still ahead of the stage that it bounds, idle products cost nothing that shows and brought the clock up, worth 2.7 us.

## What was not expected of the hardware

- TensorE started products on the other column half ahead of program order (e1: 1174.61 us, ahead of three records from 1175.04 on).
- A row of numbers is read by one instruction at much less than one read each. In the changed kernel (duration in ns, min/median/max):

```profile
L186 SPq TENSOR_LOAD <-scratch x89: 294/299/318, 377.8 to 994.6; - x89
...
L186 ACTq TENSOR_LOAD <-st_group x14: 750/760/796, 467.8 to 964.0; - x14
```

Four numbers take 299 ns on SP, where one took 268 before, and six 760 on ScalarE, where one took 278 [rows 5]. The forecast had bounded six between 278 and 1.7 us and took the lower end; nothing hung on it.

- Where GpSimd waited for its own last scatter, the program ended 6.1 us after that scatter's start (e7); where SP waited for it, 4.4 us after (e10).
